# Expert stages: an inverse token list, slot tiles gathered and results scattered inside the expert loop, expert numbers read one per iteration

**Trace summary.** How to read it: one execution, slowest core, us unless ns; L and a number is a source line. 1 busy time by engine, 2 the same in 40 slices (tenths; PEclk the granted TensorE clock), 3 DMA queues, 4 the chain that set the end, 5 groups by cost and what they waited for, 6 DMA issues and landing times. The chain is left out here.

```text
span 1492.2 us, 19221 instructions
## 1 busy us (share of the span) xinstructions
PE 1024.5 (69%) x6093; PEld 790.5 (53%) x6093; DVE 787.6 (53%) x2066; ACT 504.8 (34%) x1205; POOL 463.7 (31%) x726
## 2 busy tenths in 40 slices
PE   3189999944917899986194545648058988894366
PEld 3157777832714667665073443424018877784344
DVE  6822322241426757654145568969733464326787
ACT  3154445311402666664042233318301111112232
POOL 2322222213043323321403114330354465423333
PEclk8599999966967999997597787959556799886688
DMA  2190000002110000000201000000023223310000
GB/s 63 59 284 1 1 1 1 1 4 69 29 38 0 1 2 1 1 1 1 83 26 40 6 1 0 1 1 1 15 57 97 63 62 79 93 33 1 0 8 22
DMA packets 86514, 46.52 MB, mean 31 GB/s; under 512 B 30224, under 2 KB 80016, under 8 KB 86288
## 3 DMA queue, kind: packets, MB, share of 16 engines
q1 hardware_dynamic: 84368, 41.09, 10.1%
q0 software_dynamic: 2048, 4.20, 0.9%
HBM read 31.27 MB, written 14.00 MB: 30 GB/s over the span
## 5 line engine op out<-in xcount | busy, mean ns | idle before, releaser
L1154 POOL TENSOR_TENSOR at_qkT<-at_part 128x512 f32<-128x512 f32 x48 | 60.9, 1269 | 144.0 <-DVE at_part L1221 144.0
L764 POOL TENSOR_SCALAR_AFFINE_SELECT cha_pr<-cha_pr 128x256 f32<-128x256 f32 x128 | 52.5, 411 | 169.4 <-ACT cha_pr L912 169.4
L958 DVE RECIPROCAL cha_rden<-cha_ps_o 128x4 f32<-128x4 f32 x64 | 11.7, 182 | 155.1 <-PE cha_ps_o L829 155.1
L1249 DVE TENSOR_REDUCE at_negm<-at_ps_s 128x1 f32<-128x256 f32 (+1 forms) x144 | 45.8, 360 | 79.0 <-PE at_ps_s L1100 73.7
L1179 ACT ACTIVATE at_pr<-at_ps_s,at_negm 128x256 f32<-128x256 f32 (+1 forms) x144 | 60.2, 424 | 78.0 <-DVE at_negm L1249 58.3
L912 ACT ACTIVATE cha_pr<-cha_ps_s 128x384 f32<-128x384 f32 x128 | 62.3, 487 | 48.5 <-PE cha_ps_s L811 48.5
L1948 PEld LDWEIGHTS dlr_ps_x<-dlr_inverse,dlr_LTm 128*128 128x128 f32 x384 | 61.2, 245 | 28.2 <-DMA dlr_inverse<-inverse_planes 22.3
L1948 PE MATMUL dlr_ps_x<-dlr_inverse,dlr_LTm 128*128 128x128 f32 x384 | 63.9, 333 | 17.1 <-DMA dlr_inverse<-inverse_planes 17.1
L385 POOL DMA_INDIRECT moe_xs<-sorted_y,m_slot x32 | 31.6, 987 | 140.5 <-DMA sorted_y<-moe_ys 131.4
L1096 PE MATMUL at_ps_s<-at_qkT 128*128 128x256 f32 (+1 forms) x288 | 67.8, 346 | 0.0
L2120 DVE TENSOR_TENSOR dlr_inverse<-dlr_ps_m,dlr_inverse 128x512 f32<-128x512 f32 x32 | 22.0, 689 | 83.3 <-PE dlr_ps_m L1963 83.1
(11 more groups left out here) (415 smaller groups left out, 2976.9 us busy)
## 6 DMA issues: line engine op xcount, KB each, us to landing
dlr_inverse<-inverse_planes SPq DMA_DIRECT2D x32, 256.0 KB, 3.9
dlr_spread<-decay_rows SPq DMA_DIRECT2D x16, 256.0 KB, 4.6
lt_planes<-all_xnT SPq DMA_DIRECT2D x16, 256.0 KB, 5.1
sorted_y<-moe_ys SPq DMA_DIRECT2D x46, 64.0 KB, 1.5
moe_xs<-sorted_x SPq DMA_DIRECT2D x10, 256.0 KB, 4.1
early_W<-in_L_ffn_W SPq DMA_DIRECT2D x1, 2048.0 KB, 10.2
early_b<-in_L_ffn_b SPq DMA_DIRECT2D x1, 2048.0 KB, 14.7
sorted_x<-all_zeros SPq DMA_DIRECT2D x1, 1472.0 KB, 7.3
```

The source lines that it names most:

```text
L764: nc.gpsimd.affine_select(out=diag, in_=diag, compare_op=ALU.is_ge, fill=0.0, base=0, pattern=[[0, 2], [1, P]], channel_multiplier=-1).the ...
L1154: nc.gpsimd.tensor_tensor(qkT[:, b % NBUF, 2 * c:2 * c + u, :].rearrange("p u t -> p (u t)"), part[:, i % 2, 0, 0:u * T], part[:, i % 2, 1 ...
L1249: ins = nc.vector.tensor_reduce(negm[:, k, j:j + 1], ps_s[:, i % 2, span(j)], AX, ALU.max, negate=True)
```

**Old kernel.**

| what | first expert stage (1) | second (3) |
|---|---|---|
| first scatter to `sorted_x` issued, us | 332.25 | |
| first transpose of a slot tile starts | 356.67 | 741.57 |
| last result addition (L497) ends | 416.2 | 800.1 |
| last residual addition (L520) ends | 441.7 | 825.6 |
| TensorE busy within 59.5 us (58.0 us) of loop | 57.4 | 56.1 |

**Reference program.**

```python
def _L0_ffn_ref(x, W1, b1, W2, b2, Wr, br):
    logits = x @ Wr + br
    idx = jnp.argmax(logits, axis=-1)
    gates = jnp.take_along_axis(jax.nn.softmax(logits, axis=-1), idx[..., None], axis=-1)[..., 0]
    ...
    for ei in range(8):
        h = jax.nn.gelu(xf @ W1[ei] + b1[ei], approximate=False)   # 128 -> 512
        y = h @ W2[ei] + b2[ei]                                    # 512 -> 128
        mask = (idxf == ei).astype(xf.dtype)
        out = out + y * (gf * mask)[:, None]
    return out.reshape(b, s, d)
```

**Patch.** The routing now also makes the inverse of the token list: for each slot row, which token stands there. VectorE compares every token's slot modulo 128 and its slot tile with rows of numbers, which gives one-hot matrices in bf16; 16 matmuls sum them, weighted by the token's place in its tile plus one and by the tile's number, into a table of 128 rows by 23 slot tiles. From it come `source` (the token to read, 0 for an unused row) and `target` (the row to write; unused rows go behind the tokens' rows). The norm stores its output as plain rows, `x_rows`. In the expert loop GpSimd gathers slot tiles from `x_rows`, 12 ahead of the results, and scatters each result tile to `y_rows` by token as soon as it has its bias. After the last scatter four plain loads bring `y_rows` back. Of the expert numbers 8 are read ahead of the loop, and one more in each iteration. The zero fill of `sorted_x` is gone, and so is the wait of the quantisation for the result stores; its scratch has a buffer of its own.

```diff
+        if rows_out is not None:
+            @block.sync
+            def _(sp):
+                rows = g.x_rows.rearrange("(n p) d -> p n d", p=P)
+                for k in range(GROUPS):
+                    sp.wait_ge(normed, (k + 1) * GROUP)
+                    r = slice(k * GROUP, (k + 1) * GROUP)
+                    sp.dma_start(rows[:, r, :], dst[:, r, :]).then_inc(rows_out, 16)
...
+            pe.wait_ge(tokens_marked, 2)
+            for k in range(2):
+                pe.wait_ge(rows_marked, k + 1)
+                for n in range(k * NT // 2, (k + 1) * NT // 2):
+                    ins = nc.tensor.matmul(ps_t[:], lhsT=row_of[:, n, :], rhs=token_of[:, n], start=(n == 0), stop=(n == NT - 1))
+            ins.then_inc(tokens_made, 1)
...
-            link(nc.vector.tensor_copy(r.slot[:], slots[:]))
+            link(nc.vector.tensor_copy(slot_i[:, 1, :], slots[:]))
+            link.issue(nc.vector.tensor_scalar(slot_i[:, 0, :], slot_i[:, 1, :], P - 1, None, ALU.bitwise_and))
+            link(nc.vector.tensor_scalar(slot_i[:, 1, :], slot_i[:, 1, :], 7, None, ALU.logical_shift_right))
+            link(nc.vector.tensor_copy(slot_f[:], slot_i[:]))
+            link.issue(nc.vector.tensor_tensor(tile_of[:], g.iota[:, 0:NS].unsqueeze(1).to_broadcast([P, NT, NS]),
+                                               slot_f[:, 1, :].unsqueeze(2).to_broadcast([P, NT, NS]), ALU.is_equal))
+            for k in range(2):
+                half = slice(k * NT // 2, (k + 1) * NT // 2)
+                nc.vector.tensor_tensor(row_of[:, half, :], g.iota[:].unsqueeze(1).to_broadcast([P, NT // 2, P]),
+                                        slot_f[:, 0, half].unsqueeze(2).to_broadcast([P, NT // 2, P]), ALU.is_equal).then_inc(rows_marked, 1)
+                if k == 0:
+                    link.settle()
+                    nc.vector.tensor_scalar(token_of[:, :, 0, :], tile_of[:], g.place[:, NS:NS + 1], None, ALU.mult).then_inc(tokens_marked, 1)
+                    nc.vector.tensor_tensor(token_of[:, :, 1, :], tile_of[:], g.iota[:, 0:NT].unsqueeze(2).to_broadcast([P, NT, NS]),
+                                            ALU.mult).then_inc(tokens_marked, 1)
 
             link(nc.vector.tensor_tensor(past[:], g.iota[:, 0:NS].unsqueeze(2).to_broadcast([P, NS, E_]),
                                          tcum[:].unsqueeze(1).to_broadcast([P, NS, E_]), ALU.is_ge))
             link(nc.vector.tensor_reduce(texpf[:], past[:], AX, ALU.add))
             link(nc.vector.tensor_scalar(texpf[:], texpf[:], float(E_ - 1), None, ALU.min))
-            link(nc.vector.tensor_copy(r.texp[:], texpf[:]))
+            link.issue(nc.vector.tensor_copy(r.texp[:], texpf[:]))
+
+            dve.wait_ge(tokens_made, 1)
+            link(nc.vector.tensor_copy(unused[:], ps_t[:, 0, :]))
+            link(nc.vector.scalar_tensor_tensor(token[:], ps_t[:, 1, :], float(P), unused[:], ALU.mult, ALU.add))
+            link.issue(nc.vector.tensor_scalar(r.source[:], token[:], -1.0, 0.0, ALU.add, ALU.max))
+            link(nc.vector.scalar_tensor_tensor(unused[:], token[:], 0.0, g.place[:, 0:NS], ALU.is_equal, ALU.mult))
+            link(nc.vector.scalar_tensor_tensor(r.target[:], unused[:], -1.0, token[:], ALU.add, ALU.add))
...
-            pool.wait_ge(g.zero_filled, 16)
-            for n in range(NT):
-                pool.indirect_dma_start(out=g.sorted_x, out_offset=bass.IndirectOffsetOnAxis(ap=r.slot[:, n:n + 1], axis=0),
-                                        in_=g.xn[:, n, :], in_offset=None).then_inc(scattered, 16)
-
-            pool.wait_ge(y_out, 16 * NS)
-            for n in range(NT):
-                pool.indirect_dma_start(out=yg[:, n, :], out_offset=None, in_=g.sorted_y,
-                                        in_offset=bass.IndirectOffsetOnAxis(ap=r.slot[:, n:n + 1], axis=0)
-                                        ).then_inc(gathered[n // GROUP], 16)
+            def gather(j):
+                pool.indirect_dma_start(out=xs[:, j, :], out_offset=None, in_=g.x_rows,
+                                        in_offset=bass.IndirectOffsetOnAxis(ap=r.source[:, j:j + 1], axis=0)
+                                        ).then_inc(sorted_in[j // GROUP], 16)
+
+            pool.wait_ge(r.rows_out, 16 * (NT // GROUP))
+            for j in range(AHEAD):
+                gather(j)
+            for j in range(NS):
+                pool.wait_ge(y_biased, j + 1)
+                pool.indirect_dma_start(out=g.y_rows, out_offset=bass.IndirectOffsetOnAxis(ap=r.target[:, j:j + 1], axis=0),
+                                        in_=ys[:, j, :], in_offset=None).then_inc(scattered, 16)
+                if j + AHEAD < NS:
+                    gather(j + AHEAD)
 
         @block.sync
         def _(sp):
             if r.quantise:
                 sp.wait_ge(raw_cleared, 1)
                 load_ffn_weights(sp, g, raw, raw_loaded)
-            sp.wait_ge(scattered, 16 * NT)
-            for k, (a, c) in enumerate(parts):
-                sp.dma_start(xs[:, a:c, :], g.sorted_x.rearrange("(n p) d -> p n d", p=P)[:, a:c, :]).then_inc(sorted_in[k], 16)
-            for j in range(NS):
-                sp.wait_ge(y_biased, j + 1)
-                sp.dma_start(g.sorted_y[j * P:(j + 1) * P, :], ys[:, j, :]).then_inc(y_out, 16)
+            sp.wait_ge(scattered, 16 * NS)
+            rows = g.y_rows[0:NT * P, :].rearrange("(n p) d -> p n d", p=P)
+            for k in range(NT // GROUP):
+                n = slice(k * GROUP, (k + 1) * GROUP)
+                sp.dma_start(yg[:, n, :], rows[:, n, :]).then_inc(gathered[k], 16)
 
         @block.tensor
         def _(pe):
-            expert = [pe.value_load(r.texp[0:1, j:j + 1], min_val=0, max_val=E_ - 1) for j in range(NS)]
+            load_expert = lambda j: pe.value_load(r.texp[0:1, j:j + 1], min_val=0, max_val=E_ - 1)
+            expert = [load_expert(j) for j in range(KNOWN)]
...
-                pe.wait_ge(sorted_in[k], 16)
+                a, c = parts[k]
+                pe.wait_ge(sorted_in[k], 16 * (c - a))
...
+                if i + KNOWN < NS:
+                    expert.append(load_expert(i + KNOWN))
...
-                dve.wait_ge(y_out, 16 * NS)
                 link(quantise_round(link, nc, by_scale(raw), inv[:], by_scale(unit), by_scale(magic)))
...
-                    dve.wait_ge(gathered[n // GROUP], 16 * GROUP)
+                    dve.wait_ge(gathered[n // GROUP], 16)
...
-        g.sorted_x = nc.dram_tensor("sorted_x", (NS * P, D), F32, kind="Internal").ap()
-        g.sorted_y = nc.dram_tensor("sorted_y", (NS * P, D), F32, kind="Internal").ap()
+        g.x_rows = nc.dram_tensor("x_rows", (NT * P, D), F32, kind="Internal").ap()
+        g.y_rows = nc.dram_tensor("y_rows", ((NT + NS) * P, D), F32, kind="Internal").ap()
```

More of the change, by code:

```diff
@@ L101, in load_later @@
     sp.wait_ge(g.zeros_made, 1)
-    sp.dma_start(g.sorted_x.rearrange("(n p) d -> p n d", p=P), g.zeros[:, 0:D].unsqueeze(1).to_broadcast([P, NS, D])).then_inc(g.zero_filled, 16)
     sp.dma_start(g.inverse_planes.rearrange("(p n d) -> p n d", p=P, d=P + 1),
@@ L142, in _, with norm_block @@
             nc.gpsimd.tensor_copy(g.ident_b[:], g.ident[:]).then_inc(made, 1)
-            nc.gpsimd.iota(g.iota_i[:, 0:32], pattern=[[1, 32]], base=0, channel_multiplier=0).then_inc(made, 1)
-            pool.wait_ge(made, 9)
+            nc.gpsimd.iota(g.iota_i[:, 0:P], pattern=[[1, P]], base=0, channel_multiplier=0).then_inc(made, 1)
+            nc.gpsimd.iota(g.place_i[:, 0:NS], pattern=[[P, NS]], base=NT * P + 1, channel_multiplier=1).then_inc(made, 1)
+            nc.gpsimd.iota(g.place_i[:, NS:NS + 1], pattern=[[1, 1]], base=1, channel_multiplier=1).then_inc(made, 1)
+            pool.wait_ge(made, 11)
         @block.vector
         def _(dve):
-            dve.wait_ge(made, 9)
-            nc.vector.tensor_copy(g.iota[:], g.iota_i[:, 0:32]).then_inc(made, 1)
-def norm_block(nc, g, name, src, dst, dstT, gain=None, shift=None, product=None):
+            dve.wait_ge(made, 11)
+            nc.vector.tensor_copy(g.iota[:], g.iota_i[:]).then_inc(made, 1)
+            nc.vector.tensor_copy(g.place[:], g.place_i[:]).then_inc(made, 1)
+def norm_block(nc, g, name, src, dst, dstT, gain=None, shift=None, product=None, rows_out=None):
     GROUP = 4
@@ L267, in route_block @@
         texpf = s.sb("texpf", [P, NS])
-        chain, centred, exps_ready, onehot_ready, counts_ready = map(
-            s.sem, ("chain", "centred", "exps_ready", "onehot_ready", "counts_ready"))
+        ps_t = s.ps("ps_t", [P, 2, NS])
+        slot_i = s.sb("slot_i", [P, 2, NT], I32)
+        slot_f = s.sb("slot_f", [P, 2, NT])
+        row_of = s.sb("row_of", [P, NT, P], BF16)
+        tile_of = s.sb("tile_of", [P, NT, NS], BF16)
+        token_of = s.sb("token_of", [P, NT, 2, NS], BF16)
+        token = s.sb("token", [P, NS])
+        unused = s.sb("unused", [P, NS])
+        chain, centred, exps_ready, onehot_ready, counts_ready, rows_marked, tokens_marked, tokens_made = map(
```

(29 more changed lines are left out.)

**Effect.** New time over old: 0.973, so faster.

The kernel after takes 1455.41 us (median of 4 runs, 1450.12 to 1460.94) beside 1495.99 us for the kernel before on the same chip (4 runs, 1490.49 to 1499.06): a ratio of 0.973, 95% interval 0.9687 to 0.9772. The forecast was 1459 us with a range of 1443 to 1478. The profiled execution has a span of 1454.3 us, 37.9 us less than that of before.

What follows compares the result with a forecast made beforehand. TensorE's idle time before the first and after the last slot tile was taken as the limit. 2 x (12 - 5) + 15.3 + 11.4 = 41 us, from 1497.5 to 1457, given as 1459 for the clock; range 1443 to 1478.

Steps and rivals of the forecast that it cites:

- the same terms: Both expert stages: 2 x (12 - 5) us ahead of and in the loop, 15.3 and 11.4 behind, sum 41 us.
- Ahead of the loop: Each expert stage: waiting for four gathers, with 5.6 us for the list, brings the first transpose 12 us sooner.
- Behind the loop: After the last result: residual additions end 15.3 us sooner in the first stage, 11.4 in the second, where quantisation comes first.
- The forecast's own terms: First stage's end: last scatter 1.3 us, 1.8 to land, first load 2.2, 16 residual additions 4.6, ending near 426.4.
- The loop: Expert loop: GpSimd at 2.5 us a slot against 2.6 just keeps up; with fifteen register reads, 5 us added.
- the reads of the expert numbers: TensorE's stream in the loop: fifteen register reads of 0.30 us each, inside the 5 us added for both loop costs.
- What was taken off for the clock: Stages behind keep their work but may get a slightly lower clock: 1459 us said instead of 1457.
- the way to slower: GpSimd transfers issued while VectorE is busy take 2.3 us instead of 1.25; time near 1511 us; slower 0.05.

Runs made afterwards that it cites:

- the gathers alone: The change without its scatters: results leave by plain stores and 16 gathers behind the loop, as before; 1473.77 us beside 1491.28 for the kernel before, ratio 0.9895.
- the scatters alone: The change with the front of the kernel before: 16 scatters, loads and zero fill ahead of the loop; 1480.77 us beside 1491.28 for the kernel before, ratio 0.9924.

**Why the prediction was right, and where it was not.**

**The main cause.** The kernel became 40.6 us faster (1495.99 to 1455.41) because two phases of indirect transfers that GpSimd issues one after the other, about 1.25 us each, no longer stand ahead of and behind the expert loop. Between its first indirect transfer and its first matmul an expert stage waited 24.4 us and waits 6.6 to 7.8 us now (34.3 us less in the two stages); from its last result to the next stage's norm it took 28.2 us and takes 13.2 and 17.1 (26.1 us less). The list that makes this possible costs 9.5 us in both stages, and the loops grew by 8.4 us: 42.5 us in all. With the gathers alone the two stages are 19.7 us shorter than before, with the scatters alone 16.1, with both 42.5. The forecast had 41 us for the same terms.

**Ahead of the loop: the size was right.** Forecast was a first transpose 12 us sooner in each stage, with 5.6 us for the list counted against it. The traces give 13.1 us in the first stage (17.85 less 4.74) and 11.7 in the second. The list measured 4.7 us. Its two comparisons of 128x1024 took 1.22 us each, as estimated from an operation of 128x1152.

**Behind the loop: right.** Forecast 15.3 and 11.4 us, measured 15.0 and 11.1. In the second stage the quantisation runs from 773.2 to 782.9 us, and the loads of the results, issued at 776.10, have landed when the additions begin at 782.77; so the gain there is smaller, by what the quantisation hides. The forecast's own terms (1.3, 1.8, 2.2 and 4.6 us after 416.2) add up to 426.1 and not to its 426.4. In the trace the additions of the first stage end 10.0 us after the last result, beside these 9.9: the loads took 2.9 us and not 2.2, the last scatter 2.8 with its landing and not 3.1, the additions 4.3.

**The loop: the size was nearly right, the parts were not.** Forecast was 5 us a stage for two things, GpSimd that only just keeps up, and 15 reads of expert numbers at 0.30 us each. Measured were 4.0 and 4.4 us. The forecast set GpSimd's 2.5 us a slot against 2.6, which is the whole loop over 23 slots, its start and its end included. In its middle the loop needs 2.3 us (a group of four slots every 9.20 us) and GpSimd takes 2.57, so it falls behind, and the 12 tiles gathered ahead only put off the moment. By the traces the 8.4 us of both loops have three parts:

- Up to the first result, 1.5 and 1.6 us more. This part had not been seen. The loop starts after four gathers and not after all tiles are in, and the second group of transposes starts 5.57 us after the first in the first stage and 4.32 in the second, where it was 3.85; and TensorE's granted clock in the first 10 us was 0.56 and 0.57, where it was 0.61 and 0.74. Where all tiles are in at the start, this part takes 10.9 us at a clock of 0.74 and 12.0 at 0.59, so the clock may be an estimated 1.3 of the 1.6 us in the second stage and 0.4 of the 1.5 in the first, by these two.
- Gathers that come late in the middle, 1.8 and 1.5 us. With 16 tiles gathered ahead instead of 12, the time from the first to the last result falls from 50.2 and 50.4 us to 48.3 and 48.9, and TensorE no longer waits for gathers at slots 12 and 16 (0.41 and 0.97 us in the first stage).
- What is left, 0.7 and 1.3 us, is put down to the reads in the loop. The kernel before, with the same reads in its loop and nothing else changed, takes 48.6 and 48.4 us from the first to the last result, where it took 47.6: 1.0 and 0.8 us for ten reads. With all 23 ahead and 12 tiles gathered, the time stays at 50.2 and 50.4 us: as long as gathers come late, the reads cost nothing behind them.

**The step that failed: the reads of the expert numbers.** The prediction took them at 0.30 us, as a small cost in the loop. One costs 0.65 us on the queue of TensorE. 23 of them take some 15 us, in the kernel before as well (loads from 331.6 to 346.2 us in the first stage), and there they lay under the wait until 356.67 us and cost nothing. With the short wait they would be what the loop waits for: with all 23 ahead, and the rest of the change in place, the wait ahead is 14.4 us instead of 6.6 to 7.8, and the two stages take 11.8 us more. So reading 8 ahead and the others in the loop holds 11.8 of the 42.5 us, which the prediction gave to the gathers. Done alone in the kernel before, it lengthens the two stages by 1.1 us. The forecast of 12 us ahead of the loop came out right although nothing in it asks for this part of the change: it set the first transpose by the gathers alone, which is true only when few reads stand ahead. That is luck, and not the mechanism understood.

For such a read the Trainium skill, "DMA: Bandwidth & Descriptors", section "Latency and other measured facts", gives a floor of about 600 ns for a `tensor_load`. In this case 0.65 us from one read to the next is near that figure, while the rows' own duration of 0.30 us is half of it.

**What was taken off for the clock was not seen where it was placed.** The forecast put 2 us on its sum for the stages behind, at a slightly lower clock. These took 663.93 us before and 663.92 after. In their place 4.8 us were lost ahead of the first expert stage, where TensorE was granted its upper clock later (0.57 of full speed between 84 and 96 us, where it was 0.86 before). The kernel before with only its reads moved into the loop had 0.64 there and reached its first expert stage at 309.1 us, where the kernel before did at 305.9, so this does not need the change. So the spans differ by 37.9 us and the stages by 42.5. That the medians, of four runs each that spread over 9 to 11 us, differ by 40.6 and the sum was 41 is in part chance.

**What was named as the way to slower did not come.** GpSimd's indirect transfers might have taken 2.3 us each while VectorE works. In the loop, with VectorE busy for 26.07 of 63.49 us, they took 0.96 to 1.01 us, and 0.94 us with VectorE idle ahead of it; the time from one to the next rose from 1.25 to 1.28 us. The Trainium skill, "SBUF — State Buffer", section "SBUF: two separate sides", warns that GpSimd cannot write the lists of such transfers while VectorE runs an operation in a 2-port mode. By the trace, what VectorE does in this loop, which reads PSUM in every operation, holds them up by a few hundredths of a microsecond only. Work from SBUF to SBUF does more, as the second stage of the kernel before shows, where the quantisation ran beside the gathers:

```profile
803.19 1.58 POOL L385 DMA_INDIRECT moe_xs<-sorted_y,m_slot  x1 [0.30 <-issue]
803.89 0.76 DVE L1300 TENSOR_SCALAR moe_ys<-moe_h 128x1152 int32<-128x1152 int32 x1
804.68 0.76 DVE L1301 TENSOR_SCALAR moe_ys<-moe_ys 128x1152 f32<-128x1152 f32 x1
805.07 1.18 POOL L385 DMA_INDIRECT moe_xs<-sorted_y,m_slot  x1 [0.30 <-issue]
806.56 1.09 POOL L385 DMA_INDIRECT moe_xs<-sorted_y,m_slot  x1 [0.30 <-issue]
```

The gather that overlaps these two operations took 1.58 us, the next 1.18, the three after it, at the quantisation's last operations with two sources, 1.09, and those behind the quantisation 0.94. The trace does not say in which mode an operation ran; these two took 0.76 us where those with two sources took 1.36 us for as many numbers. Nothing on record reached the feared 2.3 us, and there is no such work in the expert loop.

**What is not settled.** No run has all reads ahead and 16 tiles ahead at once, so the share of the reads in the loop of the kernel after is taken from the other kernels. All loops that wait for their second group also had the lower clock in their first 10 us (0.50 to 0.57, the others 0.59 to 0.74); whether the wait brings the lower clock is not shown. Nor is the 2.9 us found by which the gains of the two halves exceed that of both together, beyond where it lies: half ahead of the loops, half behind. The experiments with 16 tiles ahead, with all reads ahead and with the reads in the loop of the kernel before are one run each; their readings rest on the trace.

**What to carry to other kernels.**

Each indirect transfer takes its issuing engine about 1.25 us here, so it is not their number that counts but whether the engine with the long pipeline stands still for them: 92 of them, most of them beside the loop, were cheaper than 64 outside it. For that each direction has to be indexed by the tile of the loop, which took an inverse list of 4.7 us. The pace that the issuing engine must keep is read in the middle of the loop (2.3 us a slot), not from the loop's length over its slots (2.6). Before shortening a wait, look at what else lies under it on every queue, the register reads too: what was free becomes the new wait, and a part of the change that is worth nothing or less by itself can carry a quarter of the gain.

**What the runs showed of the hardware.**

A read of a number from SBUF into a register takes 0.30 us in the profile's row and 0.65 us from one to the next (23 of them 14.4 us from the first start to the last), on TensorE's queue and much the same on VectorE's (340.2 to 354.4 us in that run). One in each iteration of a loop of 2.3 us a slot costs 0.08 to 0.10 us each: in the kernel before, ten of them between the first and the last result lengthened that stretch by 1.0 and 0.8 us. The whole loops became 0.4 and 1.5 us longer, as their first 10 us ran at a granted clock of 0.71 and 0.64, where it had been 0.61 and 0.74.

An indirect transfer of 128 rows takes GpSimd 0.94 to 0.96 us with VectorE idle (the first of a series up to 1.23), and 0.96 to 1.01 in a loop in which VectorE reads PSUM. Beside a quantisation from SBUF to SBUF it took 1.09 to 1.58 us, the most where VectorE's operations have one source.

Gathers of 128 rows of 512 bytes landed 2.4 to 4.1 us after their issue, and the rows give only the making of the list, 0.94 to 0.97 us. The Trainium skill, "Perfetto Trace Analysis", section "DMA Instruction — SWDGE (GPSIMD)", says so of the profile: the end it reports is the last descriptor written, not the data moved. This trace agrees: the fourth gather's row ends at 346.75 us, and the transposes that wait for it start at 348.37.
